# One mixture of experts of a fused kernel: routers for two elements at a time, and its expert groups as one sequence

### Which function is being tuned?

```python
def _L1_ffn_ref(X, routing_W, expert_bias, sW1, sb1, sW2, sb2, rW1, rb1, rW2, rb2):   # X: 4 x 256 x 128, layer-normalized
    shared = silu(X @ sW1 + sb1) @ sW2 + sb2                    # hidden width 64
    logits = einsum('btd,ed->bte', X, routing_W) + expert_bias  # 8 experts
    activation = sqrt(softplus(logits))
    top_vals, top_idx = top_k(activation, 2)
    combine = sum(one_hot(top_idx, 8) * top_vals[..., None], axis=-2)
    hdn = silu(einsum('nd,edh->enh', Xf, rW1) + rb1[:, None, :])
    y = einsum('enh,ehd->end', hdn, rW2) + rb2[:, None, :]
    return shared + einsum('ne,end->nd', combine, y)
```

### What was edited?

All 20 expert groups of f1's four elements become one sequence (`mixture1`) on TensorE, ScalarE and VectorE, with `up1` one group ahead also across elements. The router's softplus and root are done for two elements at a time (`ready_soft`, `ready_sum`, `ready_comb`): for elements 0 and 1 in the last pairs of a1, for 2 and 3 during groups 2 to 9. GpSimd does two powers in a row. The turned tokens of all four elements have a place of their own. The first two groups are interleaved with the end of a1. In the other mixtures ScalarE copies the next element's turned tokens ahead of the activations of the fifth group, not of the fourth (`ready_tokens` at `4 * nch`).

```diff
 
+        xnT1 = wq0[:].rearrange("p (r s) -> p r s", r=ELEMENTS)
+        spare = wo0[:].rearrange("p c o -> p (c o)")
+        logit1, hit1, soft1, sum1, root1 = (spare[:, 64 * i:64 * i + 64].rearrange("p (r k e) -> p r k e", r=ELEMENTS, k=NT)
+                                            for i in range(5))
+        comb1 = spare[:, 320:320 + 20 * ELEMENTS].rearrange("p (r k e) -> p r k e", r=ELEMENTS, k=NT)
+
...
+
+        def tokensT(t, r):
+
+            return xnT1[:, r] if t == "f1" else xnT[:, r % 2]
+
+        GROUPS1 = 5
+        UNITS1 = GROUPS1 * ELEMENTS
+
+        def experts_to(u):
+
+            r, g = divmod(u + 1, GROUPS1)
+            return 9 * r + first_of(expert_groups("f1"), g)
...
-                if t == "f1":
-
-                    pool.wait_ge(s["f1_r_mid"], since(t, r, "r_mid") + 1)
-                    nc.gpsimd.tensor_tensor(rt[3][:], rt[2][:], pos_half[:], ALU.pow).then_inc(s["f1_r_pool"], 1)
+                if t == "f1" and r % 2:
+
+                    pool.wait_ge(s["f1_r_mid"], r // 2 + 1)
+                    for e in (r - 1, r):
+                        nc.gpsimd.tensor_tensor(root1[:, e], sum1[:, e], pos_half[:], ALU.pow).then_inc(s["f1_r_pool"], 1)
...
+                    two = t == "a1" and r == ELEMENTS - 1
+                    if two and i == 10:
+
+                        pe.wait_ge(s["f1_logit"], 1)
+                        turn_x("f1", 1)
+                    if two and i == 12:
+                        route("f1", 1)
...
+                    if t == "a1" and p == ELEMENTS * PAIRS:
+
+                        pe.wait_ge(s["a1_biased"], 2 * ELEMENTS * PAIRS)
+                        up1(0)
+                        up1(1)
                 av_both(nch * ELEMENTS - 1, range(CT))
+                if t == "a1":
+                    up1(2)
+                    turn_x("f1", 2)
+                    turn_out(nch * ELEMENTS - 1)
+                    down1(0)
+                    turn_normalized(ELEMENTS - 1, 6)
+                    down1(1)
+                    outputs(ELEMENTS - 1, 6)
+                    return
...
+            def up1(u):
+
+                r, g = divmod(u, GROUPS1)
+                if g == 0:
+                    pe.wait_ge(s["xnT"], before("f1", r, "xnT") + 1)
+                if u >= 4:
+
+                    pe.wait_ge(s["f1_act"], u - 3)
+                e = expert_groups("f1")[g][0]
+                mm(ps[:, u % 4, 0:S], w_up["f1"][:, e:e + 2, :].rearrange("p a b -> p (a b)"), xnT1[:, r], start=True, stop=True) \
+                    .then_inc(s["f1_up"], 1)
+
+            def down1(u):
+
+                pe.wait_ge(s["f1_act"], u + 1)
+                for i, e in enumerate(expert_groups("f1")[u % GROUPS1]):
+                    n = experts_to(u - 1) + i
+                    if n >= 2:
+
+                        pe.wait_ge(s["f1_y_used"], NT * (n - 1))
+                    for k in range(NT):
+                        m = mm(ps[:, 4 + n % 2, P * k:P * k + P], hT[:, u % 8 // 2, u % 2, P * k:P * k + P], w_dn["f1"][:, e, :],
+                               start=True, stop=True)
+                    m.then_inc(s["f1_down"], 1)
+
+            def mixture1(after):
+
+                for u in range(2, UNITS1):
+                    r, g = divmod(u, GROUPS1)
+                    if u + 1 < UNITS1:
+                        up1(u + 1)
+                    down1(u)
+                    if u == 2:
+                        route("f1", 2)
+                    if u == 3:
+
+                        pe.wait_ge(s["f1_logit"], 3)
+                        turn_x("f1", 3)
+                    if u == 4:
+                        route("f1", 3)
+                    if g == 2:
+
+                        pe.wait_ge(s["x_done"], before("f1", r, "x_done"))
+                        pe.wait_ge(s["f1_comb"], r // 2 + 1)
+                        for k in range(NT):
+                            m = tr(ps[0:9, 6, P * k:P * k + P], comb1[:, r, k, 0:9], ident[:])
+                        m.then_inc(s["f1_combT"], 1)
+                    if g == 3:
+
+                        pe.wait_ge(s["f1_combT_sb"], r + 1)
+                        for k in range(NT):
+                            m = mm(ps[:, 6, P * k:P * k + P], combT[0:9, P * k:P * k + P], b_dn["f1"][:], start=True, stop=True)
+                        m.then_inc(s["f1_b2"], 1)
+                    if u == UNITS1 - 3:
+                        turn_x(*after)
...
+                    two = t == "a1" and r == ELEMENTS - 1
+                    if two and i == 10:
+                        ready_tokens("f1", 1)
+                    if 1 <= r < ELEMENTS and i == (14 if two else 12):
                         copy_normalized(r - 1, 7)
-                    if r == ELEMENTS - 1 and i == 10 and after[0] != "f1":
+                    if r == ELEMENTS - 1 and i == 10 and t == "a3":
                         ready_router(*after)
-                if after[0] == "f1":
-                    ready_router(*after)
+                    if two and i == 14:
+                        ready_soft(0)
+                if t == "a1":
+                    hidden1(0)
+                    hidden1(1)
                 copy_out(nch * ELEMENTS - 1)
+                if t == "a1":
+                    ready_tokens("f1", 2)
...
+            def ready_soft(b):
+
+                two = slice(2 * b, 2 * b + 2)
+                act.wait_ge(s["f1_logit"], 2 * b + 2)
+                f(soft1[:, two], logit1[:, two], ACT.Abs).then_inc(s["f1_r_act"], 1)
+                act.wait_ge(s["f1_r_act"], 3 * b + 1)
+                f(soft1[:, two], soft1[:, two], ACT.Exp, scale=-1.0).then_inc(s["f1_r_act"], 1)
+                act.wait_ge(s["f1_r_act"], 3 * b + 2)
+                f(soft1[:, two], soft1[:, two], ACT.Ln, bias=1.0).then_inc(s["f1_r_act"], 1)
+
+            def hidden1(u):
+
+                act.wait_ge(s["f1_up"], u + 1)
+                if u >= 8:
+                    act.wait_ge(s["f1_down"], experts_to(u - 8))
+                col = expert_groups("f1")[u % GROUPS1][0] // 2
+                f(hT[:, u % 8 // 2, u % 2, :], ps[:, u % 4, 0:S], ACT.Silu, bias=b_up["f1"][:, col:col + 1]) \
+                    .then_inc(s["f1_act"], 1)
+
+            def mixture1(after):
+
+                for u in range(3, UNITS1):
+                    hidden1(u)
+                    if u == 4:
+                        ready_tokens("f1", 3)
+                    if u == 7:
+                        ready_soft(1)
+                    if u == UNITS1 - 3:
+                        ready_tokens(*after)
...
-                    if after and u == 3 * nch:
+                    if after and u == 4 * nch:
                         ready_tokens(*after)
-                    if after and t != "f1" and u == 5 * nch:
+                    if after and u == 5 * nch:
                         ready_router(*after)
...
+                    if two and i == 5:
+                        ready_spread("f1", 1)
+                    if two and i == 7:
+                        ready_normed("f1", 1)
+                    if two and i == 13:
+                        ready_logits("f1", 1)
+                    if two and i == 15:
+                        ready_sum(0)
+                    if t == "a1" and p == ELEMENTS * PAIRS:
+                        ready_spread("f1", 2)
+
+                if t == "a1":
+                    ready_normed("f1", 2)
                 add_output_bias(ELEMENTS - 1)
                 normalize(nch * ELEMENTS - 1)
-                if after[0] == "f1":
-                    ready_weights(*after)
+                if t == "a1":
+                    ready_comb(0)
+                    add_expert1(0)
+                    add_expert1(1)
                 add_output(ELEMENTS - 1, 6)
...
+            def ready_sum(b):
+
+                two = slice(2 * b, 2 * b + 2)
+                dve.wait_ge(s["f1_r_act"], 3 * b + 3)
+                v.scalar_tensor_tensor(out=sum1[:, two], in0=logit1[:, two], scalar=0.0, in1=soft1[:, two], op0=ALU.max,
+                                       op1=ALU.add).then_inc(s["f1_r_mid"], 1)
+
+            def ready_comb(b):
+
+                dve.wait_ge(s["f1_r_pool"], 2 * b + 2)
+                for r in (2 * b, 2 * b + 1):
+                    ins = v.tensor_tensor(comb1[:, r, :, 0:8], root1[:, r], hit1[:, r], ALU.mult)
+                ins.then_inc(s["f1_comb"], 1)
+                dve.wait_ge(s["f1_comb"], b + 1)
+
+            def add_expert1(u):
+
+                r = u // GROUPS1
+                for i, e in enumerate(expert_groups("f1")[u % GROUPS1]):
+                    n = experts_to(u - 1) + i
+                    dve.wait_ge(s["f1_down"], n + 1)
                     for k in range(NT):
-                        ins = v.tensor_scalar(comb[:, r % 2, k, 0:E], rt[4][:, k, 0:E], rinv[:, k:k + 1],
-                                              1.0 / 3.0 if t == "f0" else 1.0, ALU.mult, ALU.mult)
-                    ins.then_inc(s[t + "_comb"], 1)
```

(122 more changed lines are left out.)

11 lines of the change are left out of this document (removed).

### What does the profiler show before the change?

How to read it: one execution, slowest core, us unless ns; L and a number is a source line. 1 busy time by engine, 2 the same in 40 slices (tenths; PEclk the granted TensorE clock), 3 DMA queues, 4 the chain that set the end, 5 groups by cost and what they waited for, 6 DMA issues and landing times. The chain is left out here.

```text
span 1160.0 us, 26605 instructions
## 1 busy us (share of the span) xinstructions
PE 1017.4 (88%) x10022; PEld 786.4 (68%) x10022; DVE 747.0 (64%) x2355; ACT 663.9 (57%) x1351; POOL 71.8 (6%) x109
## 2 busy tenths in 40 slices
PE   5989999998999989997888877789999678888998
PEld 2667567656756779985555556568988455556888
DVE  3587478558747756667999955543333699995232
ACT  1566366456736744437889854234444589885443
POOL 2000000000000010000000021111110000000000
PEclk9999999999999999997999997759999699999999
DMA  5330000000000000013321100000001221110000
GB/s 149 84 107 3 1 1 2 1 1 2 2 1 2 2 29 2 1 38 114 94 52 44 31 1 1 0 1 2 1 2 37 94 74 44 45 42 2 5 6 10
DMA packets 38140, 32.73 MB, mean 28 GB/s; under 512 B 11175, under 2 KB 29822, under 8 KB 37886
## 3 DMA queue, kind: packets, MB, share of 16 engines
q1 hardware_dynamic: 38014, 31.03, 9.7%
HBM read 17.89 MB, written 0.52 MB: 16 GB/s over the span
## 5 line engine op out<-in xcount | busy, mean ns | idle before, releaser
L1062 ACT ACTIVATE prob<-prob,negmax 128x512 f32<-128x512 f32 x256 | 171.6, 722 | 17.0 <-DVE negmax L1397 16.7
L902 PEld LDWEIGHTS ps<-big,vals 128*128 128x128 f32 x1184 | 144.7, 192 | 7.0 <-DVE vals L1613 3.1
L1318 DVE CUSTOM_DVE_ANT_0 prob<-ps,bias 128x768 f32<-128x768 f32 x128 | 121.2, 951 | 43.4 <-PE ps L628 43.2
L902 PE MATMUL ps<-big,vals 128*128 128x128 f32 x1184 | 146.7, 276 | 1.5 <-DVE vals L1613 1.4
L1397 DVE CUSTOM_DVE_ANT_0 prob<-ps,bias 128x512 f32<-128x512 f32 x192 | 124.7, 687 | 14.2 <-PE ps L713 11.2
L1188 ACT ACTIVATE vals<-ps,bup_f 128x256 f32<-128x256 f32 x244 | 101.9, 478 | 52.1 <-PE ps L863 51.8
L1011 ACT ACTIVATE prob<-prob,negmax 128x768 f32<-128x768 f32 x128 | 120.0, 937 | 15.1 <-DVE negmax L1318 9.3
L713 PE MATMUL ps<-kst,qst_m 64*128 64x512 f32 x256 | 69.0, 524 | 49.5 <-DVE negmax L1397 39.6
L863 PE MATMUL ps<-xnT,big 128*128 128x256 f32 x448 | 107.0, 384 | 5.9 <-ACT vals L1188 5.9
L1623 DVE SCALAR_TENSOR_TENSOR X<-ps,comb,X 128x128 f32<-128x128 f32 x192 | 57.5, 344 | 79.0 <-PE ps L902 76.3
L628 PE MATMUL ps<-keysT,qm 64*128 64x512 f32 (+1 forms) x512 | 98.9, 503 | 8.1 <-DVE qm L1303 2.9
(11 more groups left out here) (192 smaller groups left out, 1439.4 us busy)
## 6 DMA issues: line engine op xcount, KB each, us to landing
kst<-k_parts SPq DMA_DIRECT2D x128, 64.0 KB, 2.1
qst_m<-q_parts SPq DMA_DIRECT2D x256, 16.0 KB, 1.8
big<-in_L_ffn_We_dram SPq DMA_DIRECT2D x2, 1024.0 KB, 7.5
big<-in_L_ffn_W_dram SPq DMA_DIRECT2D x2, 1024.0 KB, 8.1
ctx_tok<-in_ctx_dram SPq DMA_DIRECT2D x4, 256.0 KB, 3.3
wkv<-in_L_xattn_Wkv_dram SPq DMA_DIRECT2D x1, 1024.0 KB, 5.3
big<-in_L_ffn_We_dram SPq DMA_DIRECT2D x8, 128.0 KB, 5.4
big<-in_L_ffn_rw_dram SPq DMA_DIRECT2D x1, 1024.0 KB, 5.6
```

The lines of the kernel that those rows point to most:

```text
L902: m = mm(ps[:, 4 + n % 2, P * k:P * k + P], hT[:, u % 8 // 2, u % 2, P * k:P * k + P], w, start=(c == 0), stop=(c == nch - 1))
L1062: f(p, p, ACT.Exp, bias=negmax[:, u % 32:u % 32 + 1], scale=-1.0).then_inc(s[t + "_exped"], 1)
L1318: v.tensor_tensor_reduce(out=prob[:, u % 4, 0:nk], in0=sc, in1=bias0[:], scale=-scale, scalar=NEVER, op0=ALU.add, op1=ALU.min, accum_out=n ...
```

### What were the times without the change?

| what | before |
|---|---|
| measured time | 1157.17 us (1156.27 to 1160.21) |
| the profiled execution's own time; its span | 1161.78 us; 1160.0 us |
| busy PE, DVE, ACT, POOL | 88%, 64%, 57%, 6% |
| f1's first `down`, and the first product of a2 behind it | 680.92 us, 739.59 us |
| TensorE in one element of f1 beside `up` and `down`, at the full clock | weights turned 0.38 us, biases 0.71, tokens turned 0.44, routing 0.51 |
| VectorE, one expert sum (128x128), mean | 0.344 us |

### What happened to the run time?

Run time went down by 2.7%.

The kernel after takes 1130.22 us (median; 1127.33 to 1134.08) against 1158.69 us for the kernel before beside it, a ratio of 0.973 (95% interval 0.9704 to 0.9756): about 28 to 31 us less. The profiled execution took 1129.68 us, its span is 1127.9 us against 1160.0.

A forecast was written before the change was run, and what follows sets the result against it. The prediction took f1 to be bound by a router in the middle of each element, with no engine full. It took 13 us for f1 and 6 us for the later copy off 1157 us: 1138 us, range 1131 to 1147.

The forecast's parts named there:

- both mechanisms: f1: the router out of the middle of each element, 13 us less; third and fourth mixture: copying later, 6 us less.
- the later copy: Third and fourth mixture: copying after the fourth group's activations removes seven TensorE waits of 0.84 us, 5.9 us in all.
- the clock of the next stage: Attention a2, behind f1: the prediction gave no term for it; it spoke of TensorE's clock only within f1.
- the slow side: f1: delayed attention tail leaves TensorE idle, clock stays low, every element takes 16.9 us; 1163 us; slower 0.03.
- The terms of f1: f1: 10.5 us an element, 42 us for four, and about 4 us of router; 58.7 us become about 46.
- the router pair that stays inside: f1: one router pair's table loads and two powers (5.8 us) can't all be hidden, about 4 us.
- a share for the two banks: f1: two banks pass sums to one another, so 10.5 us an element against TensorE's own 9.6 us.
- The end of the attention: Attention ahead of f1: the other router pair's Ln and Exp loads and GpSimd's 5.8 us use up the earlier start's saving.

### Why was the prediction wrong?

The direction and both mechanisms were right, but the stage behind the change was taken as unchanged, and two other terms were mis-sized. The forecast was 1138 us with a range down to 1131; the time was 1130.22 us. The forecast took off 13 us for f1 and 6 us for the later copy, 19 us. Between the two profiled executions there are 32.1 us: 18.0 us less in f1, 8.0 in a2 and 8.2 from the third mixture on, and 2.2 us more ahead of f1.

- **The main cause of the gain: the router's slow steps stood between the elements of f1.** f1 went from 58.7 to 40.65 us. With the table loads of Exp and Ln and GpSimd's power left out of the kernel before and nothing reordered, f1 took 42.8 us: 15.9 of the 18.0 us are these steps. The single sequence of 20 groups is left with 2.1 us; alone, with the steps still in place, it was not run.
- **The step that failed most: the clock of the next stage was put at nothing.** The prediction looked at the clock within f1, and used it for the slow side, but took a2 as unchanged. a2 has the same instructions before and after and went from 36.4 us at a mean granted clock of 0.60 to 28.4 us at 0.97. Filling TensorE's pauses in f1 with products that nothing reads, in the kernel before, gave a2 28.4 us and f1 54.3 us, and 1.3% of the whole time, with no useful work moved. The Trainium skill, TensorE: Matmul & The Clock Gate, HAM oscillation — how this bites in real kernels, describes short bursts of products with a longer wait for DMA behind each, after which the next burst starts at the low clock. The pauses here were shorter than the work between them (2.80 us in an element of 13.6 us) and waits for other engines, and the clock fell too; with f1's pauses filled, f1 and a2 took 12.4 us less.
- **The terms of f1 were too large.** The forecast was about 46 us: 10.5 us for each of four elements, and about 4 us for the router pair that stays inside, whose table loads and powers "can't all be hidden". For that pair TensorE waited 1.59 us for ScalarE behind the table loads and 0.89 us for VectorE behind the powers, 2.5 us. VectorE waited only 0.7 us for GpSimd, since the powers ran while earlier groups were added. The rest of f1 is 38.2 us, 9.5 us an element. The 10.5 us were TensorE's own work, put at 9.6 us, and a share for the two banks; but the 9.6 us add up durations that overlap, and TensorE was busy 34.1 us of the 40.65, 8.5 us an element.
- **The end of the attention was forecast as even, and nearly is**: of 2.2 us more ahead of f1, 1.5 us are there before that attention begins, from a cause that stays open.
- **The later copy was mis-sized.** It was put at seven times the 0.84 us of the wait rows, 5.9 us. The wait row begins only at the modelled end of the turning product; without the wait the next product starts 0.27 us after the turning began, with it 1.28 us, and the first products are 0.10 us longer: 1.1 us each, 7.8 us. With the later copy alone the kernel took 0.9925 of its time, and the third and fourth mixtures were 7.5 us shorter, 4.2 and 3.3. The attention between them, which nothing touched, took 149.1 to 151.7 us over the traces; that scatter makes up the rest of the 8.7 us there and of the 8.2 us of the whole change.
- **The slow side did not come.** It needed the low clock to stay through f1; the four elements were at 0.88, 0.97, 1.00 and 1.00.

With a2 at its old 36.4 us the kernel would have taken about 1138 us, the forecast itself, and that would have been luck: the other stages gained 24.1 us and not 19, and the traced execution of the kernel before was 4.6 us longer than the 1157.17 us from which the forecast started.

What stays open is when exactly a2 falls to the low clock. It was there in the traces of the kernel before (after one element at the high level) and with the later copy alone (from its first product, though f1's last element had a clock of 1.00). It fell in the last element with the router's steps left out. In four traces it stayed up, in two of them but for the end of the last element: the kernel after, the same with the early copy, the same with a pause of 5.10 us put 10.7 us ahead of a2, and the kernel before with f1's pauses filled. With a2's own waits filled it climbed to the high level behind the unchanged f1, in 28.8 us. So both a2's own waits, 2.6 us in an element of 7.2 us, and what lies ahead of it bear on its clock, and neither settles it alone. Each of these is one traced execution. Of all timed executions only the mean clock of the whole kernel is known: 0.951 to 0.965 in the 28 of the kernel before that were run beside the experiments, 0.973 to 0.980 in the four of the kernel after, so the higher clock is not that of one trace. But the new f1 with the early copy took 1144.77 us once (0.970) and the filled pauses of f1 1165.69 us once (0.958), against medians of 1135.95 and 1148.32 us, and where these lost their clock no trace tells.

### What carries over to other kernels?

Where a small step with slow parts (table loads, a GpSimd power) stands between two equal stretches of work, take it out of the middle, for several elements at a time, before changing the order of the work: leaving these steps out was worth 15.9 of the 18.0 us. Look at the granted clock of the stage behind a change too: a stage of short waits can gain or lose a fifth of its time without being touched, and a few unread products in the waits show whether it does; take several executions, for the clock differs between them. Size a wait on TensorE from start to start of the products around it, with the wait and without, not by the wait row alone.

### What did the runs show of the hardware?

- A TensorE clock that was low from the start of a stage of short waits (0.3 to 0.9 us) stayed low for the stage's length (39.3 us for a2 against 27.5 to 28.8 us at the high level). In another trace, with nine unread products an element in those waits, a low clock at the start was back at the high level within the first element of 8.6 us.
- GpSimd's power on 128x16 numbers took 2.90 us, a product of the same size 0.22 us; two powers in a row took 5.76 us.
- Inside f1 Exp and Ln each had a table load of 1.28 us of its own, in both kernels, and the next activation began within 0.03 us of a load's end. The Trainium skill, ScalarE: Activation LUTs, What ACT_TABLE_LOAD costs, gives about 1283 ns for the load, which the rows show, and a further drain of about 1380 ns, which they don't show here.
